# Root of the next image's variance moved to the vector engine: a bit guess and three Newton steps in turns 40 to 47

**Profile.** One profiled execution on the slowest core, in us unless ns is written; L12 is line 12 of the kernel. 1 busy time (PEld: TensorE's weight loads), 2 busy tenths in 40 slices (PEclk: granted clock), 3 DMA queues, 4 the chain that ended last, 5 costly groups with the idle time before them and its releaser, 6 DMA issues. The chain is left out here.

```text
span 3750.6 us, 107535 instructions
## 1 busy us (share of the span) xinstructions
PE 3507.4 (94%) x31974; PEld 2975.0 (79%) x31974; DVE 2372.2 (63%) x6267; ACT 2143.5 (57%) x5921; POOL 1659.6 (44%) x2575
## 2 busy tenths in 40 slices
PE   6989898989899999969999999999999969979999
PEld 4656565656566565669999999999999969979998
DVE  5868787777778786843333333333333359988898
ACT  5979797888888797944443333333333324345554
POOL 2736364645556464710003333333334436646665
PEclk8999999999999999989999999999999979989999
DMA  6232332323141423211110000000001200000000
GB/s 219 69 99 74 92 82 89 85 64 105 59 113 48 120 56 115 59 67 50 50 46 0 0 0 0 0 0 0 0 12 62 62 21 1 1 25 24 35 35 35
DMA packets 202870, 194.34 MB, mean 52 GB/s; under 512 B 35744, under 2 KB 191136, under 8 KB 199456
## 3 DMA queue, kind: packets, MB, share of 16 engines
q1 hardware_dynamic: 171168, 177.15, 15.2%
q10 hardware_dynamic: 31360, 12.87, 1.3%
HBM read 123.30 MB, written 66.58 MB: 51 GB/s over the span
## 5 line engine op out<-in xcount | busy, mean ns | idle before, releaser
L196 PE MATMUL bank<-h,w_hh 128*128 128x128 f32 x8032 | 933.8, 275 | 0.0
L196 PEld LDWEIGHTS bank<-h,w_hh 128*128 128x128 f32 x8032 | 917.0, 192 | 0.0
L241 ACT ACTIVATE h<-bank,bg 128x128 f32<-128x128 f32 x1008 | 370.1, 367 | 818.7 <-PE bank L196 818.6
L1582 ACT ACTIVATE Pr<-bank,nmx 128x256 f32<-128x256 f32 x1568 | 722.6, 477 | 110.4 <-DVE nmx L1700 96.7
L1521 POOL TENSOR_TENSOR Pr<-Pr,rden 128x768 f32<-128x768 f32 x392 | 574.7, 1466 | 389.4 <-DVE rden L1767 389.4
L1700 DVE TENSOR_REDUCE nmx<-bank 128x1 f32<-128x256 f32 x1568 | 556.2, 416 | 207.5 <-PE bank L1868 204.8
L287 DVE SCALAR_TENSOR_TENSOR inp<-bank,b_in,tz 128x256 f32<-128x256 f32 x196 | 85.8, 479 | 696.4 <-ACT tz L224 696.4
L1513 POOL COPY kg<-kT 128x64 f32 x1568 | 315.0, 244 | 341.3 <-DMA row<-ix 187.0
L1879 PE MATMUL bank<-ident,Pr 128*128 128x128 f32 x3136 | 449.8, 284 | 16.5 <-DVE Pr L1756 9.6
L1591 ACT ACTIVATE PT<-bank 128x512 f32<-128x512 f32 x784 | 427.2, 604 | 36.4 <-PE bank L1879 33.8
L1879 PEld LDWEIGHTS bank<-ident,Pr 128*128 128x128 f32 x3136 | 338.6, 142 | 116.0 <-issue 74.4
(11 more groups left out here) (265 smaller groups left out, 6497.9 us busy)
## 6 DMA issues: line engine op xcount, KB each, us to landing
v_rows<-v_padded SPq DMA_DIRECT2D x168, 232.0 KB, 3.3
vg<-v_windows SPq DMA_DIRECT2D x1176, 32.0 KB, 2.0
first_gates<-gate_sums SPq DMA_DIRECT2D x28, 512.0 KB, 2.6
gate_sums<-first_gates SPq DMA_DIRECT2D x28, 512.0 KB, 3.6
v_padded<-vpad SPq DMA_DIRECT2D x56, 232.0 KB, 2.1
X<-in_x SPq DMA_DIRECT2D x8, 1568.0 KB, 15.2
vg<-v_windows ACTq DMA_DIRECT2D x392, 32.0 KB, 2.7
x_backup<-X SPq DMA_DIRECT2D x8, 1568.0 KB, 6.0
```

The lines of the kernel that those rows point to most:

```text
L196: ins = pe.matmul(bank[m][:, tt * COLS:(tt + 1) * COLS], w_hh[:, k, m * 128:(m + 1) * 128], prev[:, k, :], start=False, stop=(k == NH - 1) ...
L241: act.activation(h[:, 2 * q + tt, m, :], bank[m][:, tt * COLS:(tt + 1) * COLS], ACT.Tanh, bias=bg[:, 0, m:m + 1]).then_inc(s_h, 1)
L1582: act.activation(Pr[:, par, j, :], bank[j][:, 0:KEYS], ACT.Exp, bias=nmx[:, par, j:j + 1], accum_out=den[:, par, j:j + 1])\
```

**Timings so far.**

| | us |
|---|---|
| median of 3 runs (lowest, highest) | 3751.95 (3751.21, 3754.92) |
| the profiled execution, its own time | 3752.41 |
| its span in the profile | 3750.6 |
| layer 0: eight images, from the start to about | 1612 |
| one image of the loop, branch to branch of PE (second to third image) | 197.9 |
| busy over the span: PE, PEld, DVE, ACT, POOL | 3507, 2975, 2372, 2144, 1660 |

**Computes.**

```
def _gn(v, G=32, eps=1e-5):            # 32 groups of 4 channels
    m = mean of the group;  s = variance of the group
    return (v - m) / sqrt(s + eps)

# layer 0: attention over windows
x = x + _L0_conv_ref(_gn(x), W_qkv, b_qkv, lepe_w, lepe_b, W_o, b_o)
```

**Modification.** ACT's square root of the variance goes, in the loop and ahead of it. DVE now computes the reciprocal root alone: it shifts the bits of the variance right by one, subtracts them from a constant (`input_guess`), and does three Newton steps (`input_step`, three instructions each, the third with two). The last product writes A directly, and Bb follows (`input_scale`, now two instructions). Subtraction and square are written as `tensor_scalar` in place of `tensor_tensor` and `scalar_tensor_tensor`. The number of DVE instructions per image in this chain goes from 12 to 16. All of it for the next image now stands in turns 40 to 47, in a new function `small(w)` that comes ahead of L1767 instead of behind it: mean in 40, square in 41, eps in 42, guess in 43, steps in 44, 45 and 46, scale in 47. PE's two small products move from turns 39 and 41 to 40 and 42.

```diff
-            MEAN_AT, VAR_AT = 39, 41
+            MEAN_AT, VAR_AT = 40, 42
...
-                dve.tensor_tensor(it, mi[:, 0:1], im, ALU.subtract).then_inc(s_id, 1)
...
+                dve.tensor_scalar(it, bank[7][:, 0:1], mi[:, 0:1], None, ALU.subtract).then_inc(s_id, 1)
+            def input_square(dve, m):
+                dve.wait_ge(s_id, m * IN_DVE + 2)
+                dve.tensor_scalar(iv, it, it, mi[:, 1:2], ALU.mult, ALU.add).then_inc(s_id, 1)
...
-            def input_root(act, m):
-                act.wait_ge(s_id, m * IN_DVE + 4)
-                act.activation(ir, iv, ACT.Sqrt).then_inc(s_ir, 1)
+            def input_guess(dve, m):
+                dve.wait_ge(s_id, m * IN_DVE + 4)
+                dve.tensor_scalar(ir.bitcast(U32), iv.bitcast(U32), 1, None, ALU.logical_shift_right).then_inc(s_id, 1)
+                dve.wait_ge(s_id, m * IN_DVE + 5)
+                dve.tensor_scalar(ir.bitcast(I32), ir.bitcast(U32), -1.0, float(0x5f3759df), ALU.mult, ALU.add).then_inc(s_id, 1)
+
+            def input_step(dve, m, i):
+                d0 = m * IN_DVE + 6 + 3 * i
+                dve.wait_ge(s_id, d0)
+                dve.tensor_scalar(it, iv, ir, ir, ALU.mult, ALU.mult).then_inc(s_id, 1)
+                dve.wait_ge(s_id, d0 + 1)
+                dve.tensor_scalar(it, it, -0.5, 1.5, ALU.mult, ALU.add).then_inc(s_id, 1)
+                if i < 2:
+                    dve.wait_ge(s_id, d0 + 2)
+                    dve.tensor_scalar(ir, ir, it, None, ALU.mult).then_inc(s_id, 1)
...
             def input_scale(dve, m):
+                dve.wait_ge(s_id, m * IN_DVE + 14)
+                dve.tensor_scalar(A[:, bass.ds(m, 1)], it, ir, None, ALU.mult).then_inc(s_id, 1)
+                dve.wait_ge(s_id, m * IN_DVE + 15)
+                dve.tensor_scalar(Bb[:, bass.ds(m, 1)], im, A[:, bass.ds(m, 1)], -1.0, ALU.mult, ALU.mult).then_inc(s_id, 1)
...
                             if w >= 2:
                                 attended(w - 2)
+                            small(w)
                             dve.wait_ge(s_ex, (n * P2 + w) * PAIRS + 4)
                             dve.reciprocal(rden[:, par, 0:3], den[:, par, 0:3]).then_inc(s_rd, 1)
                             between(w)
```

More of the change, by code:

```diff
@@ L1643, in _ @@
                     input_mean(dve, 0)
+                    input_square(dve, 0)
                     input_var(dve, 0)
+                    input_guess(dve, 0)
+                    for i in range(3):
+                        input_step(dve, 0, i)
                     input_scale(dve, 0)
@@ L1732, in attended, with small @@
                             second(w)
+                        def small(w):
+                            if more and w == NWIN - 1:
+                                dve.wait_ge(s_ldx[2], 16 * (B - 2))
+                                input_aggregate(dve, following(n))
+                            if more and w == MEAN_AT:
+                                input_mean(dve, following(n))
+                            if more and w == MEAN_AT + 1:
+                                input_square(dve, following(n))
+                            if more and w == VAR_AT:
+                                input_var(dve, following(n))
+                            if more and w == VAR_AT + 1:
+                                input_guess(dve, following(n))
+                            if more and 0 <= w - VAR_AT - 2 < 3:
+                                input_step(dve, following(n), w - VAR_AT - 2)
+                            if more and w == VAR_AT + 5:
+                                input_scale(dve, following(n))
                         def between(w):
@@ L1742, in between @@
                                 out_stats(b)
-                            if more and w == NWIN - 1:
-                                dve.wait_ge(s_ldx[2], 16 * (B - 2))
-                                input_aggregate(dve, following(n))
-                            if more and w == MEAN_AT:
-                                input_mean(dve, following(n))
-                            if more and w == VAR_AT:
-                                input_var(dve, following(n))
                         def finish(w, par):
@@ L1771, in image @@
                         attended(P2 - 1)
-                        if more:
-                            input_scale(dve, following(n))
                         add_out(NBLK - 1)
```

21 lines of the change are left out of this document (4 added, 17 removed).

**Forecast.** Prediction: PE's own branch bounds the loop seams, so a shorter ACT chain gains little. Terms -0.5 - 1.5 + 1.0 - 10.3 + 11.2 - 6.2 + 4.0 = -2.3 us from 3752.41 gave 3750, range 3742 to 3758.

**Outcome.** The edit hardly moved the run time (-0.19%).

The changed kernel takes 3746.53 us (median of 19 runs, 3742.44 to 3753.07), the kernel before 3752.42 (19 runs, 3750.42 to 3759.78) on the same chip. The ratio is 0.9981 with a 95% interval of 0.9974 to 0.9988: a gain of 0.19%, some 6 to 7 us. The interval leaves out no change at all, but the gain is just short of the 0.2% (7.5 us) that the prediction called distinguishable. The forecast was 3750, so the time fell inside its range of 3742 to 3758, and the direction was right; the gain is over twice the 2.3 us that the sum gave.

What follows compares the result with a forecast made beforehand.

Steps and rivals of the forecast that it cites:

- Loop seams, -0.5: Six loop seams: ACT's `xb` comes over 2 us earlier, but PE still waits for its branch; -0.5 us in all.
- Seventh seam, -1.5: Seventh seam, without long branch: PE's first block starts 2.1 to 2.6 us earlier, half perhaps lost to the clock; -1.5 us.
- Start, +1.0: Kernel start: the new chain of twelve instructions takes 2.86 us, on the path to the first product; +1.0 us.
- Stall and small work of turns 39 and 41, -10.3: Turns 39 to 48: removing this work, mostly the stall at POOL, saves 1.47 us per image; -10.3 us over seven.
- the new instructions, +11.2: Turns 40 to 47: delayed reciprocal and DVE's own order, two ways, together cost 1.6 us per image; +11.2 us over seven.
- Form or place: Turns 39 to 48: new form alone saves nothing; the gain comes from the place ahead of L1767; no separate size.
- Clock at turn 41, -6.2: Turn 41: PE's 1.2 GHz stretches, 1.25 us in each of five images, go with the stall; -6.2 us.
- Clock given back, +4.0: First blocks behind six seams: some run longer at 1.2 GHz, 0 to 1.3 us each; +4.0 us.
- B: Rival, loop seams: both table loads were the bound, giving 2.1 us each, -12.6 more, 3737 us; chance 0.05.
- C: Rival, turns 43 to 47: DVE's steps cost the full 3.1 us per image, +8.2 in all, 3760 us; chance 0.09.
- D: Rival, turns 44 to 47: spread-out delays bring slow stretches to every image's end, 3759 to 3765 us; chance 0.07.
- A: Rival, clock: turn 41's slow stretches go, nothing given back, seventh seam gives 2.6; 3739 to 3745 us; chance 0.15.

Runs made afterwards that it cites:

- e3: The changed kernel with the small instructions of turns 40 to 47 behind the reciprocal instead of ahead of it: 3743.51 us, ratio to before 0.9970.
- e5: The changed kernel with subtraction and square in old form and place in turn 39, root still on DVE: 3761.74 us, ratio to before 1.0021.
- e2: The kernel before with subtraction and square in the new `tensor_scalar` form, in their old place in turn 39: 3746.46 us, a single run.
- e6: The changed kernel with a spare copy and a spare two-input subtraction added in turn 39, beside POOL's product: 3752.8 us, ratio to before 1.0004.
- e10: The changed kernel run again, unaltered, on the same chip as e9: 3744.55 us, ratio to before 0.9980.
- e7: The changed kernel with an unused square root on ACT, and so its table load, put back per image but the last: 3746.1 us, ratio to before 0.9986.
- e8: The changed kernel with twelve spare one-column copies on DVE ahead of its loop: 3744.63 us, ratio to before 0.9978.
- e1: The kernel before with mean, square and eps moved to turns 40 to 42 in the new form, root left on ACT: 3742.45 us, ratio 0.9970.
- e9: The changed kernel with Newton steps and scale moved to the seam, and twelve spare DVE copies ahead of the loop: 3741.09 us, ratio to before 0.9973.

**Why the prediction was right and wrong.**

**Loop seams, -0.5: right.** From the start of the branch to the first block it is 0.24 us less over six; the branches themselves took 0.2 us more in sum, and PE's wait behind them 0.45 less. PE starts 0.26 us behind its branch at all six, with `xb` ready 2 us before. By the Trainium skill (Runtime: NRT & Kernel Launch, Instruction fetch mechanics) such a branch stalls until its target has been fetched; the trace agrees with a stall that does not come from ACT: 3.30 to 3.86 us at six seams, with `xb` done 2 us earlier than before, and 0.08 on leaving.

**Seventh seam, -1.5: too small.** PE starts 2.26 us earlier behind its branch, in the range given, but I took half of that away, since I expected full clock to return at the same moment as before. It never left: the first block runs at 1.00, which is 1.73 more. Together -4.0. The 1.73 is not sure to come with the shorter wait: in e3 and e5, where PE starts just as early, this block takes 4.18 and 5.16 us.

**Start, +1.0: right,** measured +1.24; the twelve instructions take 3.02 us where I worked out 2.86.

**Stall and small work of turns 39 and 41, -10.3, and the new instructions, +11.2: the second too large.** The first was read from two images of the same trace, and only both together can be measured. The new chain costs 28.98 - 27.90 = 1.08 us per image, and 0.23 more behind turn 48 (7.79 against 7.56), so 9.1 in all, not 11.2. Turns 45 and 46 got longer by 0.36 and 0.19, where I said 0.6 and 0.3, and 47 by 0.19. e3 shows which of my two ways carries it: behind the reciprocal the chain still costs 0.95 of the 1.31 us per image, so the way over the delayed reciprocal, for which I had allowed up to 1.5, carries 0.36.

**Form or place: wrong.** I wrote that the new `tensor_scalar` form alone would save nothing and that the gain comes from the place ahead of L1767. e2 shows that the form alone removes the stall, e3 that with this form the place ahead of the reciprocal is not needed. I took a rule of the Trainium skill for a whole class of instruction. The Trainium skill (SBUF — State Buffer, Who interferes with whom) ties the lock for `tensor_scalar` to a mode that reads one operand through both ports; the Trainium skill (VectorE: DVE Perf Modes, Mode 2×_2P) says that this mode splits the operand in two halves along its outermost dimension longer than one. One column has nothing to split. The runs agree: 0.21 and 0.27 us beside POOL for one column, 1.44 for 256 columns, and 1.06 for a subtraction of two one-column tensors. The sum did not suffer, as the change has both form and place.

**Clock at turn 41, -6.2: right,** -6.5. Five slow stretches are gone, and e5 and e6, with the stall, have three and six of them, where no kernel without it has one.

**Clock given back, +4.0: too small.** Over six images the first two blocks grew by 3.7 us, the way from the third block to turn 8 by 4.6: +8.3, just above my bound of 7.9. I had looked for it in the first block alone; three images have it in turns 0 to 8. The size varies with the execution: the same sum is +10.0 in e10, which is the same kernel, +8.0 in e7 and +4.6 in e8. That the clock gives back what the turns gain is not shown either: e5 and e6, whose turns 39 to 48 are longer than before, have +7.4 and +11.1. All eleven other traces have 55.7 to 58.7 us for the first two blocks, and only the one trace of the kernel before has 52.65; why is left open. Part of the growth, up to 1.7 us in the second block, is DVE's later return from its branch (e8), which I had not seen coming: my reading of the earlier trace rows named that gap but took it as fixed.

**Not forecast: image 0, -4.9.** Its first turns lose a long stretch at about 1.2 GHz, which the kernel before has at 59 to 73 us (granted clock 0.50 and 0.53 in its two halves). e5 and e8 have it too. Every kernel here differs in this stage (66.8 to 72.4 us): the changed kernel has 66.95 and, in e10, 67.73, and e8, with the same code from the first block to turn 8, has 72.38. So I count it as chance of the clock and not as an effect of the change. Whether the medians hold it too can't be read from one trace each. Without it sum and spans would agree to 0.6 us, and that would be luck, since the other misses cancel: misses of -2.5 (seventh seam), -2.1 (steps), -4.9 (image 0) and +4.3 (given back) make -5.2, and the small terms, the turns left out and the other layers bring +0.9, so that the spans differ by -6.6 and not by -2.3.

**Rivals.** B falls: the load was hidden (e7). C falls: the steps cost 1.3 us per image, not 3.1. D falls in its own place, turns 44 to 47, which have no slow stretch, but what it says, that the clock falls elsewhere, happened in the first blocks and first turns, in smaller size. A's seventh seam, -2.6, was nearer to the measured -4.0 than mine, and its "nothing given back" was wrong.

**What to carry to other kernels.**

Before paying for a rewrite, split it into its parts: here two small instructions written in another form gave as much as the whole change (e2, in one run; e1), and the part that the change is named after loses 0.2% when alone. A small instruction with two tensor inputs on DVE beside a long product on POOL waits for its end, and a form with one input and a scalar column avoids this. The time of a stage that runs partly at 1.2 GHz varies from one execution to the next by as much as the change is worth, so compare several traces of the same kernel, and the loop's period beside the stage, before a difference there is called an effect.

**What the runs showed that was not expected.**

- A two-input one-column DVE instruction is held by POOL's product to its end (1.06 us), a one-input `tensor_scalar` of one column is not (0.21 and 0.27), one of 256 columns is (1.44 against 0.35).
- The time that DVE loses at its loop branch depends on where the loop stands: 6.8 to 7.0 us, or 5.5 to 5.6 with twelve instructions more ahead of it. The Trainium skill (Runtime: NRT & Kernel Launch, Instruction fetch mechanics) describes fetches in fixed blocks of instructions, which fits this; where the block's edge lay was not tried.
- PE's slow stretches can repeat with the loop: in e1 six images in a row show the same two, and the period stays about 198.0 us although 2.4 us of the turns are gone. It need not be so: in e9, with turns as short, the period falls to 195.9 us in one image. What decides between a first block of 5 and one of 6.3 us is left open.
